# Copies of split queries and keys from SBUF to SBUF, with single PSUM banks for small causal scores

### What does this kernel compute?

```python
Q, K, V = x @ Wq + bq, ctx @ Wk + bk, ctx @ Wv + bv      # split into H heads of dh = 128 // H
scores = jnp.einsum('bhqd,bhkd->bhqk', Q, K)             # causal: minus 1e10 above the diagonal
attn = jax.nn.softmax(scores * scale, axis=-1)
out = jnp.einsum('bhqk,bhkd->bhqd', attn, V)             # then Wo, the residual, a layer norm
```

### What does the change do?

The copies of the parts go from `PARTS` straight into the blocks, one copy for each of the six blocks, of 128 KB for queries. The columns of the query and key weights and biases are ordered by dimension first and head second on the host, so that a part's rows come in the order of a block's partitions. The two shift rows are written by one copy. In the causal self-attention the small score tiles (128 or 256 columns a head) lie side by side in a single PSUM bank, which may also be the bank `MB`, where before two banks were taken; the smallest take four heads at once. The planner's costs are changed to match, and its table of bonuses is replaced, so the order of the whole program is another.

```diff
-PARTS_ORDER = {"q": (0, 1, 2), "k": (2, 1, 0)}
-RUNS = ((5, 0, 2, 1), (3, 0, 1, 2), (0, 0, 0, 3))
+BLOCK_PARTS = {"q": (0, 1, 2, 0, 1, 0), "k": (2, 1, 0, 1, 0, 0)}
...
+    L_.row_steps = ([(0, 0)] if L_.self_attention else []) + [(c, p) for c in range(L_.self_attention, L_.chunks)
+                                                             for p in range(2)]
+    L_.tile_steps = [(k, p) for k in range(L_.key_tiles) for p in range(2) if (k, p) != (3, 1)]
...
 BONUS = {
...
-            self.step("SP", ("part",) + key + (part,), b, 0.58, [(source,) + key, ("part",) + key + (part - 1,) if part else None], landing=1.80)
-        for part in range(3):
-            self.step("SP", ("stack",) + key + (part,), b, 0.38,
-                      [("part",) + key + (part,)] + after + ([("stack",) + key + (part - 1,)] if part else []),
-                      landing=3.0 if n < P else 5.5)
-        self.parts_left[w] = ("part",) + key + (2,)
+            for block in range(BLOCKS):
+                if BLOCK_PARTS[w][block] == part:
+                    self.step("SP", ("stack",) + key + (block,), b, 0.55, [(source,) + key] + after,
+                              landing=2.0 if n < P else 3.0)
+        self.parts_left[w] = [("stack",) + key + (block,) for block in range(BLOCKS)]
...
-            def part(w, name, b, part):
+            def stack(w, name, b, block):
...
+                if L is not L1:
+
+                    sp.wait_ge(*shifted_scores_ready.at((BEFORE[name].name, b)))
...
                 if part == 0:
                     sp.wait_ge(*high_ready.at((w, name, b)))
                 else:
                     sp.wait_ge(*parts_ready.at((w, name, b, part)))
-                sp.dma_start(dram[:, PARTS_ORDER[w].index(part), :, 0:n], PARTS[:, i, part, 0:n]).then_inc(
-                    *parts_in_dram[w, b, part].tick(name, 16))
...
-                first_block, q_part, k_part, parts = RUNS[run]
-                sp.wait_ge(*parts_in_dram[w, b, parts - 1].at(name))
-                first = q_part if w == "q" else k_part
-                src = dram[:, first:first + parts, :, 0:n].rearrange("h t d c -> (t d) h c")
-                sp.dma_start(dst[first_block * L.dh:(first_block + parts) * L.dh, b, 0:L.H, 0:n], src).then_inc(
+                sp.dma_start(dst[block * L.dh:(block + 1) * L.dh, b, 0:L.H, 0:n], PARTS[:, i, part, 0:n]).then_inc(
                     *stacked[w, b].tick(name, 16))
...
-                for part in range(SHIFT_PARTS):
-                    r = SHIFT_ROW + part
-                    sp.dma_start(QS[r:r + 1, b, GROUP * i:GROUP * (i + 1), :],
-                                 MT[part * GROUP:(part + 1) * GROUP, b, i % 2, :]).then_inc(
-                        *shift_stacked[b][i % 2].tick((name, i), 16))
+                sp.dma_start(QS[SHIFT_ROW:SHIFT_ROW + SHIFT_PARTS, b, GROUP * i:GROUP * (i + 1), :],
+                             MT[0:SHIFT_PARTS * GROUP, b, i % 2, :]).then_inc(
+                    *shift_stacked[b][i % 2].tick((name, i), 16))
...
-                for m in range(2):
+                for m in range(GROUP if (c, p) == (0, 0) and L.self_attention else 2):
...
+                        if L.self_attention and c < 2:
+                            out = half_of(key)[:, m * n:(m + 1) * n]
+                        else:
+                            out = pair_of(key)[:, m, lo:lo + n]
...
+                for m in range(GROUP if k == 3 else 2):
...
+                    if L.self_attention and k >= 2:
+                        out = half_of(key)[0:kn, m * n:(m + 1) * n]
+                    else:
+                        out = pair_of(key)[0:kn, m, lo:SEQ]
...
-                Vector.parts_left[w] = [parts_in_dram[w, b, part].at(name) for part in (1, 2)]
+                Vector.parts_left[w] = [stacked[w, b].at(name)]
...
-                    act.wait_ge(*parts_in_dram[w, at, 0].at(left))
+                    act.wait_ge(*stacked[w, at].at(left))
...
+    def by_dim(n, a):
+        h = heads.get(n)
+        return a if h is None else a.reshape(a.shape[:-1] + (h, D // h)).swapaxes(-1, -2).reshape(a.shape)
```

More of the change, by code:

```diff
@@ L135 @@
     BASE.setdefault((L_.name, b_), g_)
+for L_ in FLOAT_LAYERS:
+    L_.row_steps = ([(0, 0)] if L_.self_attention else []) + [(c, p) for c in range(L_.self_attention, L_.chunks)
+                                                             for p in range(2)]
+    L_.tile_steps = [(k, p) for k in range(L_.key_tiles) for p in range(2) if (k, p) != (3, 1)]
 LAYERS = {L.name: L for L in QUANT_LAYERS + FLOAT_LAYERS}
@@ L148 @@
 BONUS = {
[7 rows of a table removed]
-    ('', 'sa', 1): 26, ('', 'sa_o', 0): -5, ('', 'sa_o', 1): 53, ('', 'sa_x', 0): -3, ('', 'sa_x', 1): 30,
[72 rows of a table removed]
-    ('take', 'a2_o', 1): -99, ('take', 'ca_o', 0): -14, ('take', 'ca_o', 1): 82, ('take', 'ca_x', 0): -107,
-    ('take', 'ca_x', 1): 506, ('take', 'ff2_x', 1): 49, ('take', 'l1_o', 0): -3, ('take', 'l1_o', 1): 50,
-    ('take', 'l1_x', 0): 36, ('take', 'l1_x', 1): 135, ('take', 'l3_x', 0): 39, ('take', 'l3_x', 1): -47,
-    ('take', 'ln1', 0): 75, ('take', 'ln1', 1): 61, ('take', 'ln2', 1): 48, ('take', 'ln3', 0): -24,
@@ L233 @@
-    ('take', 'ln3', 1): 10, ('take', 'sa_o', 0): -114, ('take', 'sa_x', 0): -58, ('tile', 'ca', 0): -13,
[4 rows of a table removed]
-    ('turn', 'ca_o', 0): -123, ('turn', 'ca_o', 1): -2, ('turn', 'ca_x', 0): -38, ('turn', 'ca_x', 1): 115,
-    ('turn', 'l1_o', 0): 81, ('turn', 'l1_o', 1): -24, ('turn', 'l1_x', 0): -17, ('turn', 'l1_x', 1): 52,
-    ('turn', 'l3_x', 1): -57, ('turn', 'ln1', 0): 41, ('turn', 'ln1', 1): 4, ('turn', 'ln2', 0): 8,
-    ('turn', 'ln2', 1): -116, ('turn', 'ln3', 0): 12, ('turn', 'ln3', 1): 267, ('turn', 'sa_o', 0): -104,
@@ L242 @@
-    ('turn', 'sa_o', 1): -43, ('turn', 'sa_x', 1): -219, ('values', 'ca', 0): 127, ('values', 'ca', 1): -81,
-    ('values', 'l1', 0): 46, ('values', 'l1', 1): 24, ('values', 'l3', 0): 199, ('values', 'sa', 0): 83,
+    ('', 'a1', 0): 170, ('', 'a1', 1): 295, ('', 'a1_o', 0): -73, ('', 'a1_o', 1): -44, ('', 'a2', 0): 236,
+    ('', 'a2', 1): -7, ('', 'a2_o', 1): -25, ('', 'ca', 0): -218, ('', 'ca', 1): 124, ('', 'ca_o', 0): -37,
+    ('', 'ca_o', 1): 56, ('', 'ca_x', 0): 4, ('', 'ca_x', 1): -44, ('', 'ff0', 0): -43, ('', 'ff0', 1): -8,
[5 rows of a table added]
@@ new lines @@
+    ('', 'sa_o', 1): -5, ('', 'sa_x', 0): 173, ('', 'sa_x', 1): -7, (0, 'ca', 0): -63, (0, 'ca', 1): 332,
[70 rows of a table added]
+    ('take', 'ca_o', 0): 21, ('take', 'ca_o', 1): 130, ('take', 'ca_x', 0): 3, ('take', 'ca_x', 1): 280,
[3 rows of a table added]
+    ('take', 'ln3', 1): 23, ('take', 'sa_o', 0): 88, ('take', 'sa_o', 1): -13, ('take', 'sa_x', 0): 18,
+    ('take', 'sa_x', 1): -64, ('tile', 'ca', 0): 9, ('tile', 'ca', 1): 96, ('tile', 'l1', 0): -6,
[4 rows of a table added]
+    ('turn', 'ca_o', 0): 165, ('turn', 'ca_x', 0): 142, ('turn', 'ca_x', 1): -68, ('turn', 'ff2_x', 0): -37,
@@ new lines @@
+    ('turn', 'l1_o', 0): 5, ('turn', 'l1_o', 1): -23, ('turn', 'l1_x', 0): 61, ('turn', 'l1_x', 1): 58,
+    ('turn', 'l3_x', 0): -142, ('turn', 'l3_x', 1): 278, ('turn', 'ln1', 0): 53, ('turn', 'ln1', 1): -80,
+    ('turn', 'ln2', 0): 460, ('turn', 'ln2', 1): -172, ('turn', 'ln3', 0): 87, ('turn', 'sa_o', 0): -30,
+    ('turn', 'sa_o', 1): 35, ('turn', 'sa_x', 1): -8, ('values', 'ca', 0): -82, ('values', 'ca', 1): 107,
+    ('values', 'l1', 0): 243, ('values', 'l1', 1): 128, ('values', 'l3', 0): -139, ('values', 'l3', 1): 90,
@@ L252 @@
     TABLE = 1.28
-    PLACES = {"MB": ("MB",), "PV": ("PV",), "half": ("H0", "H1"), "scores": ("P0", "P1"), "pair": ("P0", "P1", "H")}
+    PLACES = {"MB": ("MB",), "PV": ("PV",), "half": ("H0", "H1"), "scores": ("P0", "P1"), "pair": ("P0", "P1", "H"), "bank": ("H0", "H1", "MB")}
     def __init__(self):
@@ L379, in split @@
         n, key, left = (SEQ if w == "q" else L.keys), (w, L.name, b), self.parts_left[w]
-        self.steps[source]["after"] += [left] if left else []
+        self.steps[source]["after"] += left or []
         self.step("ACT", ("high",) + key, b, 0.12 + 0.43 * n / SEQ, [source])
@@ L391, in split @@
         for part, source in enumerate(("high", "middle", "lower")):
-            self.step("SP", ("part",) + key + (part,), b, 0.58, [(source,) + key, ("part",) + key + (part - 1,) if part else None], landing=1.80)
-        for part in range(3):
-            self.step("SP", ("stack",) + key + (part,), b, 0.38,
-                      [("part",) + key + (part,)] + after + ([("stack",) + key + (part - 1,)] if part else []),
-                      landing=3.0 if n < P else 5.5)
-        self.parts_left[w] = ("part",) + key + (2,)
+            for block in range(BLOCKS):
[3 more added lines that the diff above has]
+        self.parts_left[w] = [("stack",) + key + (block,) for block in range(BLOCKS)]
     def tiles(self, L, b):
-        return [("tile", L.name, b, i, k, p) for i in range(L.groups) for k in range(L.key_tiles) for p in range(2)]
```

(153 more changed lines are left out.)

### What does the profiler show before the change?

The page is one execution under the profiler, slowest core; times in us unless marked ns, Lnnn a source line. Parts: engine busy times, 40 slices in busy tenths (PEclk is TensorE's granted clock), DMA queues, the critical chain, the costliest instruction groups (busy, mean ns, idle before and its releaser), DMA issues. The chain is left out here.

```text
span 552.7 us, 11806 instructions
## 1 busy us (share of the span) xinstructions
PE 450.6 (82%) x4195; PEld 284.4 (51%) x4195; DVE 377.2 (68%) x938; ACT 301.9 (55%) x818; POOL 175.6 (32%) x335
## 2 busy tenths in 40 slices
PE   1677776887788778998899887989998798988893
PEld 0334444544456555765456544545556436567761
DVE  5499999999988885436276769552824617684354
ACT  1488977887879997124672141456471354501152
POOL 3078877888876888010000000000000000130000
PEclk9999999999988999999999989899999888999997
DMA  7920000000001000042207740000013210001311
GB/s 270 283 82 2 1 2 2 2 1 2 2 3 19 10 1 3 7 79 49 41 4 127 143 75 2 2 3 2 15 38 58 58 37 12 7 14 58 87 31 38
DMA packets 25149, 23.12 MB, mean 42 GB/s; under 512 B 9586, under 2 KB 24018, under 8 KB 24658
## 3 DMA queue, kind: packets, MB, share of 16 engines
q1 hardware_dynamic: 25092, 22.38, 17.2%
HBM read 17.33 MB, written 4.81 MB: 40 GB/s over the span
## 5 line engine op out<-in xcount | busy, mean ns | idle before, releaser
L1658 POOL TENSOR_SCALAR SCRATCH<-EB,RW 128x512 f16<-128x512 f32 (+1 forms) x224 | 123.5, 551 | 18.7 <-PE PAIR L987 0.8
L1521 ACT ACTIVATE EB<-PAIR,NM 128x512 f32<-128x512 f32 (+1 forms) x256 | 126.4, 509 | 3.2 <-POOL SCRATCH L1658 0.5
L1617 POOL TENSOR_TENSOR RS<-VE,HALF 128x4 f32<-128x4 f32 x16 | 17.5, 1096 | 308.9 <-DVE VE L1196 186.2
L1279 DVE TENSOR_REDUCE MX<-PAIR 128x2 f32<-128x1024 f32 x64 | 77.6, 1214 | 2.3 <-PE PAIR L966 1.8
L909 PE MATMUL PAIR<-MASK,IDB 128*128 128x256 bf16 x542 | 71.6, 278 | 0.0
L1410 DVE TENSOR_REDUCE NM<-PAIR 128x2 f32<-128x1024 f32 (+3 forms) x64 | 48.9, 819 | 27.4 <-PE PAIR L1089 27.3
L1112 PE MATMUL PAIR<-BIG,KS 98*77 98x512 bf16 (+4 forms) x208 | 56.5, 353 | 11.4 <-DMA BIG<-MT 5.1
L987 PE MATMUL PAIR<-IDH,SCRATCH 128*128 128x128 f16 (+1 forms) x640 | 50.9, 224 | 16.6 <-POOL SCRATCH L1658 16.5
L909 PEld LDWEIGHTS PAIR<-MASK,IDB 128*128 128x128 bf16 x542 | 51.8, 99 | 12.2 <-issue 4.0
L1314 DVE TENSOR_SCALAR SCRATCH<-PAIR 128x1024 bf16<-128x1024 f16 (+1 forms) x80 | 53.6, 675 | 4.7 <-PE PAIR L987 4.5
L1084 PE MATMUL PAIR<-KS,BIG 96*128 96x77 bf16 (+4 forms) x448 | 46.2, 234 | 11.0 <-DVE NM L1410 4.9
(11 more groups left out here) (111 smaller groups left out, 743.1 us busy)
## 6 DMA issues: line engine op xcount, KB each, us to landing
V<-in_v_c SPq DMA_DIRECT2D x1, 2048.0 KB
KS<-in_zeros_c SPq DMA_DIRECT2D x1, 1536.0 KB
q_parts_l<-PARTS SPq DMA_DIRECT2D x12, 128.0 KB
BIG<-q_parts_l SPq DMA_DIRECT2D x4, 384.0 KB
W<-in_weights SPq DMA_DIRECT2D x1, 1216.0 KB, 8.0
Rrows<-in_rows SPq DMA_DIRECT2D x1, 1024.0 KB, 5.9
BIG<-q_parts_l SPq DMA_DIRECT2D x4, 256.0 KB
BIG<-MT SPq DMA_DIRECT2D x56, 4.0 KB
```

The source lines that it names most:

```text
L1279: ins = dve.tensor_reduce(MX[:, g % NR, 0:2], banks[:, :, :], AX_X, ALU.max)
L1521: ins = act.activation(E[:, r, bank, at:at + L.keys], banks[:, bank, at:at + L.keys], ACT.Exp, bias=NM0[:, r, i:i + 1], scale=Scalar.scale ...
L1658: ins = pool.tensor_scalar(PQ[:, r, bank, at:at + L.keys], E[:, r, bank, at:at + L.keys], RW[:, r, i:i + 1], ROUND_HALF, ALU.mult, ALU.add)
```

### How long did it take before?

| what | value |
|---|---|
| time, median of 3 runs | 552.5 us (549.25 to 552.61) |
| the profiled execution | 554.5 us, span 552.7 us |
| TensorE busy | 450.6 us (82%), of it filler 71.6 us (542 matmuls) |
| VectorE, ScalarE, GpSimd busy | 377.2 us, 301.9 us, 175.6 us |
| DMA | 25,149 packets, 23.12 MB, mean 42 GB/s |
| read from and written to DRAM | 17.33 MB, 4.81 MB |
| granted TensorE clock, mean | 0.967 |

### What was predicted before the run?

It took the end to be set by chains from projection to scores, delayed by the one copy queue. Savings of 8 (last stage), 8 (earlier stages) and 5 (shift copies) sum to 21: 552.5 - 21 = 531.5 us, range 518 to 546.

### What happened to the run time?

Slower: a run takes 4.6% more time than it did.

The changed kernel takes 577.0 us (median of 4 runs, 575.3 to 578.9), the kernel before 552.6 us beside it: a ratio of 1.046, 95% interval 1.040 to 1.053. The ratio goes by fast runs alone: one of the four of the kernel before, 562.0 us, was slow. The changed kernel is slower by 4.6%, and the predicted 531.5 us was on the wrong side.

A forecast was written before the change was run, and what follows sets the result against it.

The forecast's parts named there:

- One landing of about 2.7 us: Last stage, lowest part to row scores: issue, 2.7 us landing and 1 us queue make 4.3 us, not 16.1; 8 us kept.
- In the three earlier stages the other batch covers most of it: Three stages before the last: the other batch's work hides most of the copy delay, leaving 8 us saved for six splits.
- The rival at 560 us: Six eight-partition copies per split land in 6 us or more, delaying shift copies: about 560 us; slower by over 1%: 0.07.
- One shift copy saves an issue at each of ten waits: Weight loads waiting for shift copies: one copy instead of two saves 0.6 us on some ten waits, about 5 us.
- The copy queue holds batch 0's row scores back for 17 us in the last layer: Last stage: part finished at 500.66 us, row scores at 517.70, because the one copy queue holds the third copy; 8 us saved.
- The direct copies as the source of the gain: All stages: dropping the DRAM landing and second leg saves 8 us in the last stage and 8 us in three earlier ones.

### Why was the prediction wrong?

The prediction expected 531.5 us: 16 us saved by copies that reach the blocks sooner, 5 us by one shift copy instead of two. The kernel took 577.0 us, 552.6 us before.

The main cause: a copy into eight neighbouring partitions is slow, 57 GB/s, and the change sends the queries and keys of three of the four layers through such copies. With the eight rows of each block put six partitions apart and nothing else changed, the kernel took 522.8 us instead of 577.0 us; the copies of one batch of the self-attention ran at 129 GB/s instead of 57, and TensorE's waits of over 1 us fell from 68.9 to 18.2 us. So neighbouring partitions cost the 54 us, and without them the change is 5.5% faster than the kernel before. That 522.8 us lies in the predicted range does not bear the prediction out: the gain does not come from where it was looked for, as the points below show.

It is the partitions and not the number of DMA engines:

| destination of one copy of 128 KB | DMA share | GB/s | time of the changed kernel |
|---|---|---|---|
| 8 neighbouring partitions (as changed) | 0.53 | 57 | 577.0 us |
| 8 rows, every second partition | 0.55 | 111 | 530.7 us |
| 16 neighbouring partitions | 1.10 | 119 | 527.5 us |
| 8 rows, six partitions apart | 0.51 | 129 | 522.8 us |

Share and rate are those of the windows in which the twelve copies of queries and keys run; the share is taken from records and not exact, as 1.10 shows. A share of one half moves 57, 111 or 129 GB/s, as the rows lie. A share of about one moved 119 GB/s into 16 neighbours, and 139 GB/s (at 0.91) in the last layer of the changed kernel, whose blocks have 16 rows. The Trainium skill, SBUF — State Buffer, Door 1: The DMA port swizzle, states that four neighbouring partitions share a port for DMA, at about 27 GB/s a port: by it eight neighbours reach two ports (an estimate of 54 GB/s) and sixteen neighbours four (an estimate of 109 GB/s). The measured 57 GB/s agrees, and so, roughly, do 111 and 119 GB/s; the 139 GB/s of the last layer lies well above, and no run here shows why. The share of one half goes with eight rows in all three such kernels; the Trainium skill, DMA: Bandwidth & Descriptors, Why a DMA increments its semaphore by 16 and not by 1, states that a copy runs on the largest number of engines up to 16 that divides the outermost sizes of both sides. The trace agrees (0.51 to 0.55 against 1.10), but that was not what limited.

Point by point:

- **"One landing of about 2.7 us" after the lowest part** (the last of the three bf16 parts to be finished). This is the step that failed. The size was taken from the last read of the kernel before, 384 KB into 48 rows, and carried over to copies of another shape. In the self-attention the row scores started 20 us after the last of twelve copies was issued. In the last layer, whose blocks have 16 rows, the whole chain from the lowest part to the row scores took 6.4 us where 4.3 us was estimated. Even for the old read 2.7 us was too little: it was counted from the end of two issues, of which the second belonged to the other batch; from the end of the read's own issue (512.78 us) to the row scores (517.70 us) it is 4.9 us, the last 0.95 of them with TensorE idle.
- **"In the three earlier stages the other batch covers most of it", 8 us to be had.** These stages are where the loss lies: 63.5 of the 68.9 us that TensorE waits in the changed kernel (waits of over 1 us). The other batch covered none of the 20 us from 312 us on: the input of its next projection was ready at 313.8 us, but in TensorE's fixed order that work stood behind the row scores and ran at 338.6.
- **The rival at 560 us, six copies into only eight partitions each that hold up the shift copies.** That is what happened, with a chance of 0.07 put on any slowdown of over 1% and a time 17 us short of the real one. The diff alone said how many partitions each copy writes.
- **"One shift copy saves an issue at each of ten waits", 5 us.** The weight loads' waits for shift copies went from 8.7 to 27.0 us, since they run behind the copies of the blocks. With the rows six apart TensorE's own waits for them fell from 24.8 to 7.9 us, with the shift copy unchanged; before they were 5.1 us. Nothing of the 5 us can be seen.
- **"The copy queue holds batch 0's row scores back for 17 us in the last layer", 8 us to be had.** Wrong in its cause. In the kernel before, 53 matmuls of filler ended at 516.75 us and the row scores began at 517.70: of the 17 us, TensorE was idle before them for 0.95 us. With direct copies in the order of before, rows six apart, the queries had landed by 506 us, and the row scores still started at 516.95 us, behind the same filler. So the order held them; a quicker copy alone could give back less than 1 us there. In the changed kernel, with its new order, 4.8 us of the 8 came (52.0 us to 47.2 us from the lowest part to the end).
- **The direct copies as the source of the gain, 16 of the 21 us.** In the order of before they gave 551.6 us with 16 neighbours and 552.7 us with rows six apart, beside 552.0 and 548.9 us for the kernel before. Nothing was gained: TensorE's waits of over 1 us were only 6.6 us there from 230 us on. In the new order, with the rows six apart, the kernel is at 0.945. So what the change gains once its copies are quick comes with the new order, the single banks and the single shift copies, about 30 us (552.7 to 522.8). The prediction had no term for the order and none for the banks. The new plan has 207 fewer matmuls of filler (508 instead of 715); at 5.95 us for 53 of them that is an estimate of 23 us of the 30. Which of the three brings how much was not tried, nor the new order with the copies through DRAM, so whether it needs direct copies stays open.
- **The idle clock.** TensorE's waits also lowered its granted clock, to 0.50 at 316 to 320 us and 0.51 still at 332 to 336 us, when the work began again; the mean was 0.905, with rows six apart 0.934. No term was there for it. It is small: of the 51.0 us between the two profiled spans, 50.7 us are the waits themselves.

### What carries over to other kernels?

Before a copy is given a time, look at how many partitions it writes and how far apart they are; here a time read from a copy of another shape did not carry over. Where the order of rows is free, as along the contraction axis of a matmul, a narrow block's rows can be spread over partitions far apart; here that cost nothing and more than doubled the rate. And in a kernel with a fixed order, look at how long the engine is idle before the work that a copy feeds: where filler or other work fills the time, a quicker copy gains nothing until the order is changed, too.

### What was not expected of the hardware?

- A copy from SBUF to SBUF into eight neighbouring partitions ran at 57 GB/s, into eight partitions six apart at 129 GB/s, with the same bytes, the same runs of 1 KB and the same DMA share of about one half. A DMA share of one half was thus no sign of room: at 0.53 the copies ran at 57 GB/s while TensorE waited 20 us for them. The 129 GB/s are not set by the issues: twelve copies of 128 KB were issued in 8.5 us, which would be 185 GB/s. What sets them stays open.
- A small copy waits for the larger ones ahead of it: TensorE's longest wait for an 8 KB shift copy was 8.3 us behind copies into eight neighbours, 2.9 us with rows six apart.
